# One stationary operand for keys and queries, the mean logit by VectorE, two engines for the rows, and the second adjacency read inside the choice

## What was changed

One matmul with W3 in the left 64 columns of the stationary operand and W1 W2 in the right 64 gives keys and queries of a group together, in place of one matmul for the doubled keys and one for the doubled queries. ScalarE's copy of the keys' high part also sums it. The summed keys, replicated over 128 columns, are multiplied once a step by the transposed query weights to give one row of 256, the same on all partitions; VectorE then makes the mean logit of a tile's rows as a sum of products with that row, one instruction a tile. Queries are stored to DRAM once and loaded into both halves of the query tile. Of the eight tiles of a part ScalarE normalises the first four and VectorE the others. In the first step the first choice comes before the second read of an adjacency product, which moves into the choice.

```diff
-        q_dram = nc.dram_tensor("q_dram", [2, T, P, 2, P], F32).ap()
+        q_dram = nc.dram_tensor("q_dram", [2, T, DA, 2, P], F32).ap()
...
-        w2d = flat[0:DA, D:D + P]
-        wq = flat[:, 5 * D:6 * D].rearrange("p (c n) -> p c n", c=DC)
+        w2 = flat[0:DA, D:D + DA]
+        w_kq = flat[:, 5 * D:6 * D].rearrange("p (c n) -> p c n", c=DC)
...
-        w3d = shared[:, 0:2 * P].rearrange("p (c n) -> p c n", c=DC)
...
-        means = sb("means", [P, 2 * BUFS])
-        key_sums = sb("key_sums", [P, NGROUP + 1])
-        key_sum = sb("key_sum", [P, 2], F32R)
+        means = sb("means", [P, T])
+        key_sums = sb("key_sums", [DA, NGROUP + 1])
+        key_sum = sb("key_sum", [DA, P])
+        wq_t = gam[0:DA, :]
+        mean_row = x_in
...
-            for k in range(PARTS):
-                ts = slice(k * PER_PART, (k + 1) * PER_PART)
+            for k in range(2 * PARTS):
+                ts = slice(k * GROUP, (k + 1) * GROUP)
                 sp.dma_start(nodes[:, ts, 0:D], x.rearrange("(t p) d -> p t d", p=P)[:, ts, :]).then_inc(x_loaded[k], 16)
             for s in range(2):
                 def load_q(u, b):
-                    sp.dma_start(q_tile[:, b, :, :].bitcast(F32), q_dram[s, at(u), :, :, :]).then_inc(q_loaded[b], 16)
+                    for half in range(2):
+                        sp.dma_start(q_tile[half * DA:(half + 1) * DA, b, :, :].bitcast(F32),
+                                     q_dram[s, at(u), :, :, :].rearrange("a p h n -> (a p) h n")).then_inc(q_loaded[b], 16)
...
-                    for half in range(2):
-                        sp.dma_start(w3d[:, :, half * DA:(half + 1) * DA],
-                                     W3.rearrange("(c p) n -> p c n", p=P)).then_inc(w_loaded, 16)
...
                     for h in range(2):
                         sp.dma_start(q_dram[s, g * GROUP:(g + 1) * GROUP, :, h, :].rearrange("j p n -> p j n"),
-                                     q_parts[:, h, g * BANK:(g + 1) * BANK].rearrange("p (j n) -> p j n", j=GROUP))\
+                                     q_parts[DA:P, h, g * BANK:(g + 1) * BANK].rearrange("p (j n) -> p j n", j=GROUP))\
                             .then_inc(q_stored if g else q_first, 16)
...
+                    sp.wait_ge(mean_full, 2)
+                    sp.dma_start(gam[:, :], gamma).then_inc(gam_loaded, 16)
...
             def high_parts(s, g):
                 G = s * NGROUP + g
                 cs = slice(g * BANK, (g + 1) * BANK)
-                act.wait_ge(k_full, G + 1)
-                act.activation(k_stack[:, cs], logits[:, g % 2, :], ACT.Copy).then_inc(k_hi, 1)
-                act.wait_ge(q_full, G + 1)
-                act.activation(q_parts[:, 0, cs].bitcast(F32R), logits[:, 2 + g % 2, :], ACT.Copy).then_inc(q_hi, 1)
-
-            def normalise(k):
+                act.wait_ge(kq_full, G + 1)
+                act.activation(k_stack[0:DA, cs], logits[0:DA, g % 4, :], ACT.Copy,
+                               accum_out=key_sums[:, g:g + 1]).then_inc(k_hi, 1)
+                act.activation(q_parts[DA:P, 0, cs].bitcast(F32R), logits[DA:P, g % 4, :], ACT.Copy).then_inc(q_hi, 1)
+
+            def root_of(k):
                 ts = slice(k * PER_PART, (k + 1) * PER_PART)
                 act.wait_ge(var_ready, k + 1)
                 nc.scalar.activation(ln_b[:, ts], ln_a[:, ts], ACT.Sqrt).then_inc(std_ready, 1)
+
+            def normalise(k):
+
                 act.wait_ge(affine_ready, k + 1)
-                for t in range(k * PER_PART, (k + 1) * PER_PART):
+                for t in range(k * PER_PART, k * PER_PART + GROUP):
                     act.activation(nodes[:, t, 0:D], nodes[:, t, 0:D], ACT.Relu, bias=ln_b[:, t:t + 1],
                                    scale=ln_a[:, t:t + 1]).then_inc(h_ready, 1)
             act.dma_start(w1t, W1T).then_inc(w_loaded, 16)
-            for half in range(2):
-                act.dma_start(w2d[:, half * DA:(half + 1) * DA], W2).then_inc(w_loaded, 16)
-                act.dma_start(w3d[:, :, half * DA:(half + 1) * DA],
-                              W3.rearrange("(c p) n -> p c n", p=P)).then_inc(w_loaded, 16)
+            act.dma_start(w2, W2).then_inc(w_loaded, 16)
+            act.dma_start(w_kq[:, :, 0:DA], W3.rearrange("(c p) n -> p c n", p=P)).then_inc(w_loaded, 16)
+            nc.scalar.preload_act_table(ACT.Sqrt)
             act.wait_ge(wq_full, 1)
-            act.activation(wq, acc[:, 0:D].rearrange("p (c n) -> p c n", c=DC), ACT.Copy).then_inc(wq_ready, 1)
+            act.activation(w_kq[:, :, DA:P], acc[:, 0:DC * DA].rearrange("p (c n) -> p c n", c=DC), ACT.Copy).then_inc(wq_ready, 1)
+            root_of(0)
+            root_of(1)
             normalise(0)
+            act.wait_ge(wqt_full, 1)
+            act.activation(wq_t, acc[0:DA, D:2 * D], ACT.Copy).then_inc(wqt_ready, 1)
             transposed(0)
             for g in range(NGROUP):
+                if g + 2 < PARTS:
+                    root_of(g + 2)
                 if g + 1 < PARTS:
                     normalise(g + 1)
                 if g + 1 < NGROUP:
                     transposed(g + 1)
                 high_parts(0, g)
             nc.scalar.preload_act_table_set("natural_log_exp_and_others")
-
-            def read_means(nth, first, n):
-
-                act.wait_ge(mean_full, nth)
-                act.activation(means[:, 2 * first:2 * first + 2 * n], means_at[:, 0:2 * n], ACT.Copy).then_inc(mean_read, 1)
-
-            read_means(1, 0, BUFS)
...
                     q(act.activation(log_z, z, ACT.Ln, scale=1.0 / N))
-                    q(act.activation(gain, means[:, 2 * b:2 * b + 1], ACT.Identity, scale=1.0 / N, bias=negmax[:, b:b + 1]))
+                    act.wait_ge(mean_ready, means_before(t, s) + 1)
+                    q(act.activation(gain, means[:, at(t)], ACT.Identity, scale=1.0 / N, bias=negmax[:, b:b + 1]))
...
                     into = big[:, v, j * D:(j + 1) * D] if j < 2 else nodes[:, v, 0:D]
+                    if j == 1:
+                        act.wait_ge(mean_ready, 2 * T)
                     if j < 2:
...
-                        if k == 0 and 0 < t < T - 2:
-                            read_means(s * (T - 2) + t + 1, (b + 2) % BUFS, 1)
...
-                if s == 0:
-                    pe.wait_ge(h_ready, g * GROUP + GROUP)
+                if s == 0 and g // 2 < PARTS:
+                    pe.wait_ge((h_ready, h_half)[g % 2], (g // 2 + 1) * GROUP)
                 if G:
...
-                if g >= 2:
-                    pe.wait_ge(k_done, G - 1)
+                if g >= 4:
+                    pe.wait_ge(k_done, G - 3)
+                    pe.wait_ge(q_done, G - 3)
                 for c in range(DC):
-                    ins = nc.tensor.matmul(logits[:, g % 2, :], w3d[:, c, :], group_t[G % 2][:, c, :], start=c == 0, stop=c == DC - 1)
-                ins.then_inc(k_full, 1)
-                if g >= 2:
-                    pe.wait_ge(q_done, G - 1)
-                for c in range(DC):
-                    ins = nc.tensor.matmul(logits[:, 2 + g % 2, :], wq[:, c, :], group_t[G % 2][:, c, :], start=c == 0, stop=c == DC - 1)
-                ins.then_inc(q_full, 1)
-
-            def key_mean(s, b, place):
-
-                into = means_at[:, 2 * place:2 * place + 2]
+                    ins = nc.tensor.matmul(logits[:, g % 4, :], w_kq[:, c, :], group_t[G % 2][:, c, :], start=c == 0, stop=c == DC - 1)
+                ins.then_inc(kq_full, 1)
+
+            def mean_weights(s):
+
                 pe.wait_ge(key_summed, s + 1)
-                nc.tensor.matmul(into, q_tile[:, b, 0, :], key_sum[:, :], start=True, stop=False)
-                return nc.tensor.matmul(into, q_tile[:, b, 1, :], key_sum[:, :], start=False, stop=True)
-
-            def first_means(s):
-                for u in range(BUFS):
-                    pe.wait_ge(q_loaded[u], 16 + loads(u, s) * 16)
-                    ins = key_mean(s, u, u)
-                ins.then_inc(mean_full, 1)
+                nc.tensor.matmul(acc[:, 0:D], key_sum[:, :], wq_t, start=True, stop=True).then_inc(mean_full, 1)
...
-                        if k + 1 == NTB and remain > 3:
-                            pe.wait_ge(q_loaded[b], (nth + 1) * 16 + loads(b, s) * 16)
-                            key_mean(s, b, 0).then_inc(mean_full, 1)
...
-            pe.wait_ge(w_loaded, 16 * 5)
+            pe.wait_ge(w_loaded, 16 * 3)
             for c in range(DC):
-                ins = nc.tensor.matmul(acc[:, c * P:(c + 1) * P], w1t[:, c * P:(c + 1) * P], w2d, start=True, stop=True)
+                ins = nc.tensor.matmul(acc[:, c * DA:(c + 1) * DA], w1t[:, c * P:(c + 1) * P], w2, start=True, stop=True)
             ins.then_inc(wq_full, 1)
+            pe.wait_ge(wq_ready, 1)
+            nc.tensor.matmul(acc[0:DA, D:2 * D], w2, w1t, start=True, stop=True).then_inc(wqt_full, 1)
             transpose_group(0, 0)
-            pe.wait_ge(wq_ready, 1)
             for g in range(NGROUP):
                 project(0, g)
```

(168 more changed lines are left out.)

## What the kernel has to compute

```python
def _adj_from_feats(Xa, W1, W2, W3):
    Q = Xa @ W1
    K = Xa @ W3
    logits = Q @ W2 @ K.T / TAU
    idx = jnp.argsort(-logits, axis=1)
    vals = jnp.take_along_axis(logits, idx, axis=1)
    csum = jnp.cumsum(jax.nn.softmax(vals, axis=1), axis=1)
    k_i = jnp.sum(csum < P_NUC, axis=1) + 1
    ranks = jnp.arange(logits.shape[1])[None, :]
    keep_sorted = ranks < k_i[:, None]
    inv = jnp.argsort(idx, axis=1)
    keep = jnp.take_along_axis(keep_sorted, inv, axis=1)
    masked = jnp.where(keep, logits, -jnp.inf)
    return jax.nn.softmax(masked, axis=1)
...
S = S + jnp.eye(n, dtype=X.dtype)
Rf = S / jnp.clip(S.sum(axis=1, keepdims=True), 1e-12)
Rb = S / jnp.clip(S.sum(axis=0), 1e-12)[:, None]
Xf, Xb, Xa = (X, X, X)
Z = jnp.zeros_like(X)
for s in range(STEPS):          # STEPS = 2
    A = _adj_from_feats(Xa, W1, W2, W3)
    Xf = Rf @ Xf
    Xb = Rb @ Xb
    Xa = A @ Xa
    Z = Z + (Xf @ U1[s] + Xb @ U2[s] + Xa @ U3[s])
Y = X + Z
...
h = jnp.maximum(_layernorm(x, axis=-1), 0.0)
x = x + _L0_gnn_ref(h, adj, ...)      # X = h, S = adj
```

## The kernel as it stood

| | |
|---|---|
| median of 3 runs | 3036.2 us (3035.68 to 3038.48) |
| the profiled execution: time, span | 3034.77 us, 3032.8 us |
| PE, DVE, ACT, POOL busy | 97%, 84%, 73%, 34% |
| chain that ended last: PE share | 94% |
| 300 to 1100 us (first loop): PE, DVE, ACT busy | 800.00, 692.52, 635.44 of 800 us |
| 1450 to 2900 us (second loop): PE, DVE, ACT busy | 1448.91, 1338.07, 1111.87 of 1450 us |
| 100 to 150 us: PE, DVE busy | 35.85, 42.82 of 50 us |

### One profiled run, no edit

How to read it: one execution, slowest core, us unless ns; L and a number is a source line. 1 busy time by engine, 2 the same in 40 slices (tenths; PEclk the granted TensorE clock), 3 DMA queues, 4 the chain that set the end, 5 groups by cost and what they waited for, 6 DMA issues and landing times.

```text
span 3032.8 us, 40771 instructions
## 1 busy us (share of the span) xinstructions
PE 2954.4 (97%) x12164; PEld 2093.7 (69%) x12164; DVE 2555.9 (84%) x7930; ACT 2227.7 (73%) x3108; POOL 1037.7 (34%) x1535
## 2 busy tenths in 40 slices
PE   6899999999999998999999999999999999999997
PEld 4688888888888886544466666666666666666665
DVE  5688888888888887346299999999999999999995
ACT  5788778888778886394478787877778787877771
POOL 0645545445554440035213222222223222222323
PEclk9999999999999998999999999999999999999999
DMA  5322222222222220200211121111111121111110
GB/s 164 95 66 64 64 64 67 64 67 63 67 64 66 63 64 12 69 19 23 62 47 56 50 60 53 56 53 57 54 55 57 50 60 53 56 53 56 53 51 28
DMA packets 126024, 177.81 MB, mean 59 GB/s; under 512 B 13232, under 2 KB 60144, under 8 KB 125680
## 3 DMA queue, kind: packets, MB, share of 16 engines
q1 hardware_dynamic: 124896, 173.98, 19.2%
q10 hardware_dynamic: 784, 0.23, 0.0%
HBM read 157.38 MB, written 16.78 MB: 57 GB/s over the span
## 4 chain that ended last, share of the span: by engine, by line
PE 94%; ACT 2%; DVE 2%; issue 1%; POOL 1%; DMA 0%; ACTq 0%; DVEq 0%; POOLq 0%
PE sx L805 43%; PE acc L828 29%; PE tr L817 7%; PE logits L791 4%; PE logits L792 4%; PE sx L886 2%; PE acc L886 2%; PE logits L760 1%; PE logits L765 1%; ACT dump L620 1%; ACT nodes L561 1%; PE tr L867 0%; PE tr L749 0%; DVE shared L1207 0%; DVE scratch L1202 0%
## 5 line engine op out<-in xcount | busy, mean ns | idle before, releaser
L620 ACT ACTIVATE dump<-probs,minus 128x4096 int8<-128x4096 f32 x320 | 1185.1, 3703 | 1.4 <-ACT minus L634 0.7
L828 PE MATMUL acc<-nodes,xt 128*128 128x256 f32 x4096 | 976.2, 381 | 9.2 <-ACT xt L643 8.8
L828 PEld LDWEIGHTS acc<-nodes,xt 128*128 128x128 f32 x4096 | 773.3, 191 | 209.9 <-issue 103.1
L805 PE MATMUL sx<-big,adj_ring 128*128 128x512 f32 x2048 | 915.2, 592 | 1.1 <-issue 0.8
L643 ACT ACTIVATE xt<-tr 128x512 f32<-128x512 f32 x512 | 300.4, 593 | 535.3 <-PE tr L817 499.8
L805 PEld LDWEIGHTS sx<-big,adj_ring 128*128 128x128 f32 x2048 | 372.1, 190 | 387.6 <-issue 387.1
L805 PE MATMUL sx<-nodes,adj_ring 128*128 128x257 f32 x2048 | 481.5, 380 | 1.2 <-DVE rinv L1041 1.2
L426 POOL TENSOR_TENSOR parts<-adj_ring 128x256 f32<-128x256 f32 x256 | 264.1, 1032 | 546.4 <-DMA adj_ring<-adj_t_dram 501.5
L805 PEld LDWEIGHTS sx<-nodes,adj_ring 128*128 128x128 f32 x2048 | 373.4, 190 | 47.9 <-DVE rinv L1041 2.0
L1030 DVE TENSOR_SCALAR_CACHE_REDUCE probs<-logits 128x1024 f32<-128x1024 f32 x256 | 305.2, 1221 | 107.2 <-PE tr L817 85.5
L817 PE MATMUL tr<-ident,probs 128*128 128x128 f32 x2048 | 311.3, 275 | 18.2 <-DVE small L1353 18.2
(11 more groups left out here) (243 smaller groups left out, 3291.6 us busy)
## 6 DMA issues: line engine op xcount, KB each, us to landing
adj_ring<-adj_t_dram SPq DMA_DIRECT2D x512, 256.0 KB, 2.8
q_dram<-probs SPq DMA_DIRECT2D x32, 256.0 KB, 2.5
q_tile<-q_dram SPq DMA_DIRECT2D x64, 128.0 KB, 2.8
nodes<-x_in_dram SPq DMA_DIRECT2D x4, 1024.0 KB, 10.3
base_dram<-parts SPq DMA_DIRECT2D x32, 128.0 KB, 1.7
parts<-base_dram SPq DMA_DIRECT2D x32, 128.0 KB, 2.2
x_in<-x_in_dram SPq DMA_DIRECT2D x32, 128.0 KB, 2.0
out_dram<-x_in SPq DMA_DIRECT2D x32, 128.0 KB, 3.0
```

The costliest lines, as they stand in the source:

```text
L620: act.activation(dump[:, :], probs[:, b, :], func, bias=minus[:, e:e + 1], accum_out=into[:, b, e:e + 1]).then_inc(passes_done, 1)
L805: ins = nc.tensor.matmul(sx[:, 0:width], adj_ring[:, k % RING, c, :], src[:, ch, 0:width], start=ch == 0, stop=ch == T - 1)
L828: ins = nc.tensor.matmul(acc[:, 0:D], xt[:, k % 2, j * P:(j + 1) * P], nodes[:, ch, 0:D], start=ch == 0, stop=ch == T - 1)
```

## On the chip

New time over old: 0.9877, so faster.

The changed kernel takes 2998.9 us (median of four runs, 2998.72 to 2999.91) against 3036.02 us before, a ratio of 0.9877 with a 95% interval of 0.986 to 0.9894: 37.1 us faster. The forecast was 2989 us in a range of 2976 to 3003.

What follows compares the result with a forecast made beforehand. TensorE was taken as busy practically throughout the loops and second projection, the entry as a chain through ScalarE, TensorE and VectorE. Entry 20, projection 13.8, loops 14, less 1 for the handshake: 47 us, so 2989 us, range 2976 to 3003.

Steps and rivals of the forecast that it cites:

- The second projection: Second projection: TensorE paces it, so eight projections of 1.72 us, 13.8 us, leave it whole.
- The first logits: Entry: first logits start at about 52 us instead of 64.5, 12.5 us sooner, with VectorE holding the first groups back.
- the end of the entry: Entry, up to the first masked tile: it comes at about 113 us instead of 133.3, 20 us sooner.
- 9 for the read: Entry, first choice: its 9 us wait for the second adjacency tile goes; only the read's 0.6 us come back.
- The price of the mean row in the entry: Entry: mean row and three products ahead of the passes cost about 1.5 us, each product priced like a 0.42 us read.
- The loops: Two long tile loops: without the mean's two small matmuls, 0.25 us less for each of 58 tiles, 14 us.
- VectorE's added product in the first loop: First loop: VectorE's added 0.4 us a tile fits in its idle time.
- The handshake of the mean row: Second projection: the new handshake for the mean row gives back about 1 us.
- The way to a slower kernel: Search: moved first point sends a few tiles into repair; three entries, about 110 us, end near 3100 us; slower chance 0.03.

## Looking back

### Why the prediction was right, and where its terms were off

**The main cause.** The kernel became 37.1 us faster because TensorE, which sets the pace nearly everywhere (93% of the chain of waits after), has less to do. One projection a group in place of two is the largest part: with the projection issued twice again, the first loop started 6.4 us later and the second loop 19.8 us later, and the fastest of ten executions took 3019.6 us against 2998.9. The two small matmuls of the mean that left the loops are the second: with them alone put back the kernel took 3009.3 us, 10.4 us more. The place of the second adjacency read is the third: when it alone was undone, the second tile came 5.0 us later and the second loop 6.7. With these last two undone together the kernel took 3014.7 us, 15.8 more, about what they cost singly. All three are 35 to 37 us, about the whole. What else the change gained ahead of the first logits, some 4 us, it lost again between them and the first exponential.

**The second projection was right.** It was to lose eight projections of 1.72 us, 13.8 us, because TensorE paces it. It lost 13.3 us. A group now takes 2.66 us, transposes and projection, against 4.31.

**The first logits came as forecast, for a reason told in part.** They were to start at about 52 us, for one projection less a group and half the rows less on ScalarE, with VectorE holding the first groups back; they started at 52.22 against 64.50. VectorE's statistics, scales and rows, 7.2 us a part of eight tiles, do hold the first groups back. But halving ScalarE's rows gave little: with all rows by ScalarE again the first logits came at 53.15 us, 0.9 later, and the loop no later. What VectorE spends on its half, 2.3 us a part (1.39 us of scaling and 0.90 of clipping), is what ScalarE saves, 2.0 us. Of the 12.3 us, 8.2 come from the single projection: issued twice, it moved the first logits to 60.4 us. The other 4.1 no run took back. ScalarE's rows of the last part begin at 33.3 us instead of 37.0, and with all rows on ScalarE at 32.3, so it isn't the split; the square roots, taken ahead of the rows now where ScalarE waited 1.49 us a part for VectorE before, would fit, but that is not shown. The forecast had no term for them.

**The step that failed is the end of the entry.** The forecast took the end of the first mask for the start of the loop, at 113 us, 20 us sooner than before; its own terms (12.5 for the logits, 9 for the read, less 0.6 and 1.5) add up to 19.4. The mask was done at 115.7 us, 17.6 us sooner, but the loop's first transposes came at 121.6. TensorE takes its work in the order of the program, and ahead of the transposes stood the third adjacency tile, which may not start until VectorE has read the second one out of the same bank of PSUM, the memory that TensorE writes to. Moving that read into the choice let the choice start 7.9 us sooner (88.6 us) than with the read put back ahead of it (96.5), but put the read at 104.1 us, behind the sixteen instructions that collect the largest candidates, while the product had been ready since 95.7. TensorE was idle for 8.9 us, then ran the third tile partly at the lower clock (granted 0.58 from 104 to 112 us), 17.1 us against the 14.2 of the second, and was done 5.9 us behind the mask. With the read moved forward to 98.0 us, and nothing else changed, the transposes came at 115.9 us, right behind the mask, and the kernel took 2994.6 us. So some 4.4 us of the 10 us between forecast and measured time lay there. On the other side, the kernel before came out of 13.6 us of idling there and ran its first transposes at a granted clock of 0.50; the new one did not, which gave some 2 us that the forecast did not have (from the end of the mask to the second tile it took 38.2 us before, and 36.2 with the read moved forward). That makes the 13.9 us of the entry.

**The price of the mean row in the entry was set too low.** From the first logits to the first exponential it took 11.8 us after and 7.4 before, 4.4 us more where 1.5 were forecast. VectorE waited 3.25 us for the mean row, then copied it (0.43 us) and made the first product (0.88 us, twice the forecast price), all ahead of the second half of the logits. The rest is the clock: TensorE, idle for 3.0 us ahead of its first logits, did them at a granted clock of 0.58 (52 to 56 us), 3.4 us for the first half, where before, at 1.00, they took 2.1. With all rows by ScalarE it had 1.00 there (53 to 57 us) as well, and from the first logits to the first exponential it took 10.2 us.

**The loops were 14 us in the forecast and 11 in the runs.** The forecast took 0.25 us for each of 58 tiles. A matmul pair that shows as 0.33 us moved the work behind it by 0.20 us a tile, since the records overlap; so 0.25 was still too much. VectorE's added product in the first loop cost nothing there: the period fell by 0.194 us in the first loop, where VectorE has that product, and by 0.20 in the second, where it has not.

**The handshake of the mean row** (keys' sum, one matmul, VectorE's copy) was to give back 1 us ahead of the values, the rows of step 2 times the weights U. From the end of the second projection to the first values it took 6.1 us after and 3.8 before, 2.35 us more, and from the values to the second loop another 0.5 us was lost: 2.9 in all.

**The way to a slower kernel did not come.** The mean from the keys' high parts alone was to send tiles into the repair branch, which searches a tile's threshold again; the full-width pass that opens that branch is in neither trace.

**Some luck was in it.** Every stage gave less than forecast (the entry 13.9 of 20 us, the projection 13.3 of 13.8, the loops 11 of 14, with 2.9 instead of 1 given back), and the time lies 4 us inside the upper end of the range. The forecast did not know of the longer rhythm that the second loop can fall into: the kernel with the rows back on ScalarE, otherwise as fast, took up to 3014.9 us. The four executions of the changed kernel stayed in the shorter one.

### What to carry to other kernels

Time taken from an engine that is never idle came back nearly whole here (13.3 of 13.8 us), and what a small matmul is worth there is read from start to start of its neighbours, not from its own record (0.20 us for a pair that shows as 0.33). Where a wait is moved out of the way of one engine, look for who else waits for the thing that was moved: a read that frees a PSUM bank belongs right behind the moment when its data are ready, above all when the next user of the bank stands ahead of the critical work in its queue. Work split between two engines gains little when its half makes the other engine the slower one: here VectorE went from 4.9 to 7.2 us a part, and ScalarE alone needed 5.3 to 7.0.

### What the runs showed of the hardware that was not expected

The second loop has almost no room left on VectorE: it is busy for 479.87 of 500 us (2100 to 2600 us) in the changed kernel, against 476.09 before. The four executions of the changed kernel agree within 1.2 us, but four variants without the mean's matmuls spread over 15.6 to 19.1 us each: 3019.6 to 3038.7 with the projection doubled, 3005.0 to 3021.7 with the read undone, 2994.0 to 3009.6 with the read moved forward, 2998.4 to 3014.9 with all rows on ScalarE. The eight executions of the two variants with these matmuls, at 48.73 us a tile, stay within 1.8 and 2.9 us. The granted clock is the same in both kinds, 0.99.

Of the four variants that spread, three have a long execution in the record of the profiler, and in each of them the tiles of the second loop go from 48.53 to about 49.3 us where GpSimd's product with gamma no longer waits behind a full-width pass of VectorE: it takes 0.73 us in place of 4.8, and two one-column instructions of VectorE take 0.79 us more. With all rows on ScalarE that turn came when the product started 0.02 us ahead of the pass, having started 0.29 behind it a tile sooner. It stayed so up to the last tiles of the loop. What brings the turn about stays open, and so does whether the changed kernel can fall into the longer rhythm: its four executions did not.
